# An embedding, state-space and expert block: chunk steps in other slots, set-up in order of need, one-hot matrices in whole passes

## What was changed

Loads of the set-up are split into four groups with semaphores of their own; those of the angles go first, those of the image projection go through ScalarE's queue. The diagonal matrices, the exponent of A and both folds stand later in the order, and the first input product is VectorE's. In the chunk stage the patch statistics, the angles and turns, the row gathers, the second norm, the first convolution's evacuation and the logarithm of the step times stand in other unit slots, and absolute value and exponent of the step times are one pass over three tiles instead of two passes. The one-hot matrices of the routing are built by three tensor-tensor operations for each choice instead of 24 pairs of tensor-scalar operations, with f16 operands.

```diff
@@ -560,22 +562,22 @@
             for o in tiles:
                 p = job_wait(act, f"dt{d}_{o}", c)
                 act.activation(dtu[:, d, o, :], p[:, 0:T], ACT.Identity, bias=dtb[:, o:o + 1]).then_inc(jsem(f"dt{d}_{o}", "free"), 1)
-            for o in tiles:
+            if tiles[-1] < NC - 1:
+                return
+            for o in range(NC):
                 job_read(act, f"dt{d}_{o}", c)
-            part = slice(tiles[0], tiles[-1] + 1)
-            step = min(tiles[0], 1)
-            act.activation(ea[:, part], dtu[:, d, part], ACT.Abs).then_inc(ds.sem, 1)
-            act.wait_ge(ds.sem, ds.after(f"x{step}", e))
-            act.activation(ea[:, part], ea[:, part], ACT.Exp, scale=-1.0).then_inc(ds.sem, 1)
+            act.activation(ea[:], dtu[:, d], ACT.Abs).then_inc(ds.sem, 1)
+            act.wait_ge(ds.sem, ds.after("x", e))
+            act.activation(ea[:], ea[:], ACT.Exp, scale=-1.0).then_inc(ds.sem, 1)
         def act_log(act, c, d):
             e = 2 * c + d
-            act.wait_ge(ds.sem, ds.after("exp1", e))
+            act.wait_ge(ds.sem, ds.after("exp", e))
             act.activation(dt_[:, d], ea[:], ACT.Ln, bias=1.0).then_inc(ds.sem, 1)
...
+            if isinstance(c, int) and c == 0 and w == 1:
+                gp.wait_ge(dbu_ok, 1)
...
+        def dve_input(v):
+            v.wait_ge(dv.sem, dv.after("dt", 0))
+            v.tensor_tensor(dtu[:, 0, 0, :], dt_[:, 0, 0, :], u[:, 0, 0, :], ALU.mult).then_inc(dtu_ok, 1)
+            v.wait_ge(dtu_ok, 1)
+            v.wait_ge(brep_in[0], 16)
+            v.tensor_tensor(ring[:, 0], dtu[:, 0, 0, :].unsqueeze(1).to_broadcast([128, GN, T]), brep[:, 0], ALU.mult).then_inc(dbu_ok, 1)
...
+        fold_loads = [(bm_in.rearrange("p d j k -> p (d j k)"), a["bm_in"]), (inT.rearrange("p j o -> p (j o)"), a["inT"])]
+        tau_loads = [
             (w_tau[:].rearrange("p s k -> p (s k)"), a["w_tau"].partition_broadcast(128)),
             (b_tau[:].rearrange("p s k -> p (s k)"), a["b_tau"].partition_broadcast(128)),
             (alpha[:], a["alpha"].partition_broadcast(128)),
+        ]
+        proj_loads = [(tgam, a["tgam"]), (projT.rearrange("p k o -> p (k o)"), a["projT"]), (tbet, a["tbet"]), (projb, a["projb"])]
+        loads = [
+            (cw[:].rearrange("p o k -> p (o k)"), a["cw"]), (cb[:], a["cb"]), (dskip[:], a["dskip"]),
...
+        banks = [py] + [s[:, 512 * i:512 * i + 512] for s in states for i in range(2)]
+        GROUPS = [(d, k, h) for d in range(2) for h in range(2) for k in range(2)]
         def sp_setup(sp):
-            for i, (dst, src) in enumerate(loads):
-                if len(dst.shape) == 2 and len(src.shape) == 3:
-                    src = src.rearrange("p a k -> p (a k)")
-                sp.dma_start(dst, src).then_inc(w_in if i >= FOLDED else fold_in, 16)
-                if i == FOLDED - 1:
-                    sp_load(sp, 0)
+            for dst, src in tau_loads:
+                sp.dma_start(dst, src).then_inc(tau_in, 16)
+            sp.dma_start(ids[:], a["ids"][0:1].rearrange("a p k -> p (a k)")).then_inc(ids_in, 16)
+            sp.dma_start(taus[:], a["taus"][0:1].rearrange("a p k -> p (a k)")).then_inc(ids_in, 16)
+            sp.dma_start(ptok[:], a["p_tok"][0:1].rearrange("a p k -> p (a k)")).then_inc(patch_in, 16)
+            for dst, src in fold_loads:
+                sp.dma_start(dst, src).then_inc(fold_in, 16)
+            for dst, src in loads:
+                sp.dma_start(dst, src).then_inc(w_in, 16)
+        def act_loads(act):
+            for dst, src in proj_loads:
+                act.dma_start(dst, src).then_inc(proj_in, 16)
+            act.dma_start(pT[:].rearrange("p k t -> p (k t)"), a["p_T"][0:1].rearrange("a p k -> p (a k)")).then_inc(patch_in, 16)
...
+            v.wait_ge(proj_in, 16 * len(proj_loads))
+            for k in range(PD // 128):
+                v.tensor_scalar(gw[:, k, :], projT[:, k, :], tgam[:, k:k + 1], None, ALU.mult)
+            v.wait_ge(set_pool, 3)
+            for k in range(PD // 128):
+                o = v.tensor_scalar(betas[:, k, :], ones[:], tbet[:, k:k + 1], None, ALU.mult)
+            o.then_inc(set_dve, 1)
+            v.wait_ge(tau_in, 16 * len(tau_loads))
+            v.tensor_scalar(am[:], alpha[:, 0:2], mask[:], None, ALU.mult)
+        def dve_diagonals(v):
             v.wait_ge(w_in, LOADED)
-            v.tensor_scalar(am[:], alpha[:, 0:2], mask[:], None, ALU.mult)
             v.wait_ge(set_pool, 3)
             for o in range(NC):
                 v.tensor_scalar(skip_diag[:, o, :], ident[:], dskip[:, o:o + 1], None, ALU.mult)
                 for k in range(KC + 1):
                     v.tensor_scalar(tap_diag[:, o, k, :], ident[:], cw[:, o, k:k + 1], None, ALU.mult)
-            for k in range(PD // 128):
-                v.tensor_scalar(gw[:, k, :], projT[:, k, :], tgam[:, k:k + 1], None, ALU.mult)
-                o = v.tensor_scalar(betas[:, k, :], ones[:], tbet[:, k:k + 1], None, ALU.mult)
-            o.then_inc(set_dve, 1)
-            v.wait_ge(set_act, 9)
+        def dve_negate(v):
...
         def pe_setup(pe):
-            pe.wait_ge(fold_in, 16 * FOLDED)
-            i = 0
-            for d in range(2):
-                for k in range(2):
-                    for h in range(2):
-                        for j in range(2):
-                            mm = pe.matmul(banks[i][0:KH + k, 0:DI], bm_in[:, d, j, KH * k:KH * (k + 1) + k], inT[:, j, DI * h:DI * h + DI], start=(j == 0), stop=(j == 1))
-                        mm.then_inc(set_pe, 1)
-                        i += 1
-            pe.wait_ge(w_in, LOADED)
+            pe.wait_ge(proj_in, 16 * len(proj_loads))
             pe.wait_ge(set_dve, 3)
-            pe.wait_ge(set_act, 8)
+            pe.wait_ge(set_pool, 3)
             for k in range(PD // 128):
                 pe.matmul(pf[1][:, 0:D], ones[:], gw[:, k, :], start=(k == 0), stop=(k == PD // 128 - 1))
             for k in range(PD // 128):
                 pe.matmul(pf[0][:, 0:D], betas[:, k, :], projT[:, k, :], start=(k == 0), stop=False)
             pe.matmul(pf[0][:, 0:D], ones[0:1, :], projb, start=False, stop=True).then_inc(set_pe, 1)
             pe_img(pe, 0)
+            pe.wait_ge(fold_in, 16 * len(fold_loads))
+            pe_fold_in(pe, range(len(GROUPS)))
+            pe.wait_ge(set_act, 1)
+        def act_setup(act):
+            act_loads(act)
+            act.preload_act_table_set("natural_log_exp_and_others")
+            act.wait_ge(set_pe, 1)
+            act.activation(proj_sum[:], pf[1][:, 0:D], ACT.Copy)
+            act.activation(proj_bias[:], pf[0][:, 0:D], ACT.Copy).then_inc(set_act, 1)
+        def act_rest(act):
+            act.wait_ge(w_in, LOADED)
+            act.activation(aneg[:], aneg[:], ACT.Exp).then_inc(set_act, 1)
+            act_fold_in(act, range(len(GROUPS)))
...
-        FETCH = {14: ["load"], 16: ["rows"], 22: ["phase"]}
-        FRONT = {0: ["turns"], 2: ["reduce"], 6: ["sin"], 7: ["img", "embed", "embed_rs"], 9: ["x1"], 10: ["xT", "xT_out"]}
-        DIR = {-1: ["x01", "x01_out"], 0: ["x2", "conv0", "x2_out", "conv0_out"], 1: ["conv12"], 2: ["silu"],
-               4: ["bc", "bc_out"], 5: ["bc_store", "dt01", "dt01_out"], 6: ["dt2"], 7: ["dt2_out", "softplus"],
-               8: ["z01", "plus"], 9: ["steps", "z01_out", "z2"], 10: ["z2_out"]}
+        FETCH = {10: ["load"], 14: ["pstat"], 19: ["phase"], 23: ["turns"]}
+        FRONT = {2: ["reduce"], 3: ["rows"], 6: ["sin"], 7: ["img", "embed", "embed_rs"], 9: ["x1"], 10: ["xT", "xT_out"]}
+        DIR = {-1: ["x01", "x01_out"], 0: ["x2", "conv0", "x2_out"], 1: ["conv0_out", "conv12"], 2: ["silu"],
+               4: ["bc", "bc_out"], 5: ["bc_store", "dt01", "dt01_out"], 6: ["dt2"], 7: ["dt2_out"], 8: ["z01", "softplus", "plus"],
+               9: ["steps", "z01_out", "z2"], 10: ["z2_out"]}
         BACK = {2: ["out01"], 3: ["out01_add"], 4: ["out2"], 5: ["out2_add"], 6: ["rs"], 7: ["h2_norm"], 11: ["h2"],
-                12: ["stat3"], 13: ["rs3", "x3"], 16: ["x3T0"], 18: ["x3T0_out", "x3T1"], 20: ["x3T1_out"],
-                21: ["router"], 23: ["logits"]}
-        KEEP = {4: ["keep"], 8: ["keep_x1"], 12: ["kept"]}
+                14: ["stat3"], 15: ["rs3"], 16: ["x3"], 18: ["x3T0"], 19: ["x3T0_out"], 20: ["x3T1"], 21: ["x3T1_out"],
+                22: ["router"], 23: ["logits"]}
+        KEEP = {5: ["keep"], 8: ["keep_x1"], 12: ["kept"]}
...
         def early():
+            yield "pstat", 0, 0
             yield "phase", 0, 0
+            yield "rows", 0, 0
             yield "turns", 0, 0
             yield "reduce", 0, 0
+            yield "diagonals", 0, 0
             yield "sin", 0, 0
+            yield "rest", 0, 0
+            for step in ("embed", "embed_rs", "x1", "negate", "xT", "xT_out"):
+                yield step, 0, 0
         def prologue():
-            for step in ("embed", "embed_rs", "x1", "xT", "xT_out"):
-                yield step, 0, 0
```

(148 more changed lines are left out.)

## The program it belongs to

```python
h = concat([patches_normed(x) @ W_proj.T + b_proj,      # 16 image tokens a sample
            token_emb[x_txt] + alpha_age * t2v(age, cos) + alpha_abs * t2v(position, sin)
            + alpha_seg * seg_emb[seg]], axis=1)         # 32 text tokens a sample
# h: 64 samples x 48 tokens x 192
n = layernorm(h)
x_f, x_b = split(n @ bm_in_w.T + bm_in_b)
for x in (x_f, flip(x_b)):                               # two directions
    xc, z = split(x @ in_w.T)
    u = silu(conv_b + depthwise_conv4(xc))               # 384 channels
    dtx, B, C = split(u @ xproj_w.T)
    dt = softplus(dtx @ dt_w.T + dt_b)
    # 16 states a channel: s[t] = exp(dt*A) * s[t-1] + dt*B*u ; y[t] = sum(C * s[t])
    out += ((y + u * Dp) * silu(z)) @ out_w.T
h = h + layernorm(out @ bm_out_w.T + bm_out_b + n) * ln_g + ln_b
n = layernorm(h)                                         # 3072 tokens
out = h + sum over each token's top 2 of 8 experts: w_e * (silu(n @ Wg.T) * (n @ Wu.T)) @ Wd.T
```

## Baseline

| what | value |
|---|---|
| time, median of 3 runs | 1819.27 us (1818.51 to 1820.23) |
| profiled execution, its time | 1820.93 us |
| its span | 1819.1 us |
| PE busy | 1500.2 us (82%) |
| DVE busy | 1354.8 us (74%) |
| POOL busy | 1084.0 us (60%) |
| ACT busy | 887.0 us (49%) |
| granted TensorE clock, mean | 0.91 |
| first scan of chunk 0 | 80.81 us |
| routing begins | 1368.74 us |

### Its profile

The page is one execution under the profiler, slowest core; times in us unless marked ns, Lnnn a source line. Parts: engine busy times, 40 slices in busy tenths (PEclk is TensorE's granted clock), DMA queues, the critical chain, the costliest instruction groups (busy, mean ns, idle before and its releaser), DMA issues. The chain is left out here.

```text
span 1819.1 us, 20878 instructions
## 1 busy us (share of the span) xinstructions
PE 1500.2 (82%) x5318; PEld 890.1 (49%) x5319; DVE 1354.8 (74%) x1620; ACT 887.0 (49%) x1960; POOL 1084.0 (60%) x638
## 2 busy tenths in 40 slices
PE   5867887789688888968888896898562999999997
PEld 3434454445345444534444453454341666666665
DVE  4299899999989999999999999999967222222222
ACT  2455656566575656566565556665520222222222
POOL 2375776887677678667767776767821233333332
PEclk8788998989889898988998898899885999999999
DMA  3403122240322133032213304123106433333332
GB/s 90 161 21 142 46 103 75 101 147 19 128 71 104 61 111 135 15 145 70 104 53 119 131 19 145 45 105 122 33 13 214 136 86 84 93 84 85 91 86 53
DMA packets 60432, 165.77 MB, mean 91 GB/s; under 512 B 17086, under 2 KB 29100, under 8 KB 60364
## 3 DMA queue, kind: packets, MB, share of 16 engines
q1 hardware_dynamic: 48220, 148.91, 23.9%
q0 software_dynamic: 12144, 16.13, 4.9%
HBM read 152.98 MB, written 12.03 MB: 91 GB/s over the span
## 5 line engine op out<-in xcount | busy, mean ns | idle before, releaser
L646 POOL TENSOR_TENSOR ring<-dtu,brep 128x1536 f32<-128x1536 f32 x192 | 661.1, 3446 | 238.1 <-DVE states L657 194.9
L669 PE MATMUL py<-ring,ident 128*128 128x384 f32 x1536 | 613.8, 548 | 163.9 <-ACT yg L682 112.7
L657 DVE TENSOR_TENSOR_SCAN states<-states,ring 128x768 f32<-128x768 f32 x384 | 673.7, 1754 | 46.3 <-ACT states L633 33.3
L669 PEld LDWEIGHTS py<-ring,ident 128*128 128x128 f32 x1536 | 314.1, 212 | 438.4 <-issue 135.1
L633 ACT ACTIVATE states<-dt_,aneg 128x376 f32<-128x376 f32 x768 | 406.2, 560 | 0.0
L659 DVE TENSOR_TENSOR ring<-states,crep 128x768 f32<-128x768 f32 x384 | 367.6, 957 | 13.2
L630 ACT ACTIVATE states<-zero_cols 128x16 f32<-128x16 f32 x384 | 70.5, 184 | 437.3 <-DVE ring L659 432.1
L1388 DVE COPY yidx<-place 128x1 int32 (+1 forms) x56 | 8.5, 154 | 242.5 <-DMA out_tokens<-ys,yidx 242.4
L1315 POOL DMA_INDIRECT xs<-x_scratch,yidx x56 | 55.6, 992 | 216.7 <-DVE yweight L1394 145.5
L1342 PE MATMUL gu<-w,xsT 128*128 x440 | 154.6, 495 | 5.6 <-issue 5.0
L468 PE MATMUL pf<-xT,wxz 97*128 97x384 f32 (+1 forms) x384 | 146.4, 520 | 9.6 <-ACT zs L483 8.9
(11 more groups left out here) (226 smaller groups left out, 1566.4 us busy)
## 6 DMA issues: line engine op xcount, KB each, us to landing
brep<-b_c_rows SPq DMA_DIRECT2D x64, 768.0 KB, 4.1
crep<-b_c_rows SPq DMA_DIRECT2D x64, 768.0 KB, 5.9
rest<-in_w_rest SPq DMA_DIRECT2D x55, 384.0 KB, 3.2
w<-in_w SPq DMA_DIRECT2D x8, 768.0 KB, 7.5
wd<-in_wd SPq DMA_DIRECT2D x8, 576.0 KB, 7.9
ptok<-in_p_tok SPq DMA_DIRECT2D x8, 384.0 KB, 3.1
pT<-in_p_T SPq DMA_DIRECT2D x8, 384.0 KB, 3.9
out_tokens<-h SPq DMA_DIRECT2D x8, 288.0 KB, 2.2
```

What stands on the lines that cost most here:

```text
L646: gp.tensor_tensor(ring[:, w % NRING], dtu[:, d, o, :].unsqueeze(1).to_broadcast([128, GN, T]), brep[:, ng], ALU.mult).then_inc(dbu_ok, 1)
L657: v.tensor_tensor_scan(h_in, h_in, x_in, 0.0, ALU.mult, ALU.add).then_inc(scan_ok, 1)
L669: mm = pe.matmul(py[:, 0:T], ident[:], ring[:, w % NRING, i, :], start=(ng == 0 and i == 0), stop=False)
```

## Measured

Run time went down by 2.8%.

The changed kernel took 1766.02 us (median of 3 runs, 1763.23 to 1768.19) against 1819.27 before: 0.9717 of it, with a 95% interval of 0.9690 to 0.9744, or 53 us less. The forecast was 1782 with a range down to 1768.

The account below looks back on a forecast made before the run. The prediction took VectorE to set the loop's pace and set-up to be a serial chain. Gains of 15 (set-up), 18 (loop) and 4 (routing) summed to 37 us, giving 1782 us, range 1768 to 1806.

Parts of the forecast that it names:

- the loop: Chunk loop, paced by VectorE: about 15 us from earlier turns and at most 3 from decay waits, 18 us gained.
- the bound on the decay waits: Chunk loop: of VectorE's waits on ScalarE's decays, nothing more than 3 us returns, since ScalarE does the same work elsewhere.
- the first residual: Chunk loop: GpSimd's turns cost its 3511 ns some 2.5 us a chunk; turns a slot earlier return about 15 us.
- The set-up term: Set-up: embedding at about 25 instead of 38, 13 us, plus about 2 from the first product on VectorE; together 15.
- The routing term: Routing: 48 pairs, 17.7 us of VectorE, become whole passes of 12 to 13 us; TensorE grows about 1; gain 4.
- The feared loss: Chunk loop: logarithm beside step times makes them and decays wait 2.5 us longer in 16 directions, 40 us; about 1825.

Follow-up runs that it names:

- the loop alone: Kernel before with only the changed five slot tables, one pass of absolute value and exponent, and later logarithm: 1781.3 us against 1819.89 beside it, 0.9795.

## Looking back

### Why the prediction was wrong

The main cause of the 53 us is the chunk loop: with its new slots and the step times in one pass alone, in the kernel before, the time fell by 38.6 us (1819.89 to 1781.3). In the loop VectorE sets the pace, and two kinds of lost time went: waits for ScalarE's decays (33.3 to 6.7 us) and a residual operation held up by GpSimd (26.8 to 9.4 us). The forecast gave the loop 18 us; from the first scan to the last logits the traces show 41.5.

**The step that failed** was the bound on the decay waits: "nothing more than 3, since ScalarE does the same work in other slots". The trace gave back 26.6 us. The work is the same, but the waits stood only where a long stretch of ScalarE came ahead of a unit's decays with too little for VectorE to do meanwhile. Three moves removed such places; each was put back alone in the changed kernel, which took 1766.02 us, and 1767.51 when it ran again:
- In unit 14 of each chunk ScalarE loads a table, computes silu and loads the other table, some 5.1 us. The change puts 2.9 us of VectorE's statistics into that unit. With these alone put back the kernel took 1779.4 us and the scans of unit 16 waited 16.93 us again, as before (16.96), against 1.90.
- The evacuation of the first convolution stood ahead of the decays of unit 14 while TensorE still worked on it: ScalarE stood there for 2.20 us. With it alone put back the kernel took 1777.54 us, with 12.70 us of waits at that unit, where the kernel before had 6.88 and the changed one has none.
- Absolute value and exponent of the step times came in two passes with the logarithm right behind. With both put back alone the kernel took 1775.12 us, with 14.7 us of decay waits instead of 6.7, half of them at two units (7 and 19) that lost 8.4 us by the change.

**The right size for a wrong reason** was the first residual. The forecast charged some 2.5 of its 3.5 us to GpSimd's turns "just before it" and reckoned with 15 us back; the trace gave back 17.4. The size, read off the operation's own excess, was about right; that moving the turns would remove it was right by luck, for the reason was another. In the kernel before, VectorE waited for the turns themselves only once, 1.4 us in the first chunk; in the run with the turns put back, not at all. Before, chunk 1:

```profile
255.07 2.80 POOL L354 TENSOR_SCALAR turns<-turns 128x768 f32<-128x768 f32 x1 [0.19 <-POOL turns L350]
...
263.41 3.44 POOL L646 TENSOR_TENSOR ring<-dtu,brep 128x1536 f32<-128x1536 f32 x1
263.60 4.07 DVE L360 SCALAR_TENSOR_TENSOR resid<-turns,theta 128x768 f32<-128x768 f32 x1
```

The turns end at 257.87. The residual starts 0.19 us after GpSimd's input product and ends at 267.67, 0.82 us after the product's end at 266.85. The turns matter only by their length: they made GpSimd late, so that its product met the residual. After the change the product is ahead:

```profile
237.00 3.44 POOL L650 TENSOR_TENSOR ring<-dtu,brep 128x1536 f32<-128x1536 f32 x1
239.83 1.42 DVE L362 SCALAR_TENSOR_TENSOR resid<-turns,theta 128x768 f32<-128x768 f32 x1
```

The product ends at 240.44 and the residual at 241.25, again 0.81 later. With the turns alone put back the kernel took 1775.89 us, and the residual 22.1 us in all.

**The set-up term** came out close: 15 forecast, 13.5 measured (first scan from 80.81 to 67.28). But two errors met in it. The forecast had the embedding 13 us earlier and 2 us more from the first input product on VectorE. The embedding began 15.6 us earlier, at 22.4; from there to the first scan it took 44.85 us, 2.0 more than the 42.83 of before instead of 2 less. The first product gave less than its share: the scan then waited 1.34 us for the C rows.

**The routing term**, one-hot matrices in whole passes instead of 48 pairs, was sound: 4 forecast, 4.5 measured, with the matrices taking 13.05 us where 12 to 13 were worked out. **The feared loss**, the strongest way to a slower kernel, was a logarithm too close to the step times (put at 1825 us, though 1819 - 37 + 40 is 1822). It did not come: with it in its old place, together with the two passes, the kernel is 8 to 9 us slower.

**A cost the forecast put at nothing** was VectorE's first pass of the step times, 3.6 us longer in all (21.6 to 25.2). With 25.9 us of scan waits that went inside the loop and 18.8 for the residual and the wait ahead of it, it accounts for 41.1 of the loop's 41.5 us.

What stays open: the expert stage is 1.9 us longer by the two traces, and of that the first eight gate matmuls (4.78 to 5.48 us) show 0.7; with the loop alone, and the old routing, they took 5.48 too, and the unchanged stage reads from 412.0 to 413.8 us in the other traces. The other moves in the slot tables (row gathers, the rest of the second norm) were not put back alone, nor the two passes without the logarithm. And the prices of single moves by the medians carry some 3 us of scatter; the waits in the traces are the firmer figures.

### What to carry to other kernels

Where one engine sets the pace and another feeds it a step ahead, count the idle time of the first by its place in the period, not only by the releaser: each place names the block that is too long there. Then put work that the pacing engine must do anyway beside the feeder's longest block, and keep anything that waits for a third engine behind the feed. An operation several times longer than its twin of the same shape, with no idle time before it, is a reason to lay the other engines' timeline beside it.

### What the runs showed of the hardware

VectorE operations with two inputs in SBUF were held by GpSimd products that read SBUF. Nineteen such operations began inside one of GpSimd's input products in the trace of the kernel before, and nineteen in that of the changed kernel; none ended before the product. In the kernel before, chunk 1, a residual of 768 elements took 4.07 us instead of 0.96, and ended 0.82 us after the product. The first pass of the step times, also with both inputs in SBUF, shows the same in the changed kernel: it starts at 361.86 inside a pair of products that ends at 362.53, and ends 1.22 us after them, where it takes 1.35 us alone. The other way round a product is held: in the changed kernel one starts 0.17 us after a residual and takes 4.08 us instead of 3.44, and then holds the next residual.

```profile
87.57 0.95 DVE L362 SCALAR_TENSOR_TENSOR resid<-turns,theta 128x768 f32<-128x768 f32 x1
87.74 4.08 POOL L650 TENSOR_TENSOR ring<-dtu,brep 128x1536 f32<-128x1536 f32 x1
88.55 4.09 DVE L364 SCALAR_TENSOR_TENSOR resid<-turns,resid 128x768 f32<-128x768 f32 x1
```

The scans and the products by C, which have one of their inputs in PSUM, ran beside the same products at 1755 and 957 ns throughout. The Trainium skill's page "SBUF — State Buffer", section "SBUF: two separate sides", states this as an exclusive lock: VectorE and GpSimd share one pair of ports, an operation of VectorE with two SBUF inputs takes it against a GpSimd operation that reads SBUF, and whichever starts second is blocked for the other's whole instruction. The traces agree, with 0.81 to 0.82 us of the residual's own work left after the product's end.

The f16 operations of the one-hot matrices, with broadcast operands, took 1533 ns for 1320 elements and 3.36 us for 3072, close to the rate worked out from the f32 product: here the half-width operands brought no higher rate.
